# Low halves of the weight units: four GpSimd operations of 256 columns in place of one of 1024

### What does this kernel compute?

```python
def cross_attention(q_in, kv_in, wq, bq, wk, bk, wv, bv, wo, bo, bias_k, bias_v):   # 16 heads of 128
    qh, kh, vh = q_in @ wq + bq, kv_in @ wk + bk, kv_in @ wv + bv
    kh, vh = one_more_key(kh, bias_k), one_more_key(vh, bias_v)
    weights = softmax(qh @ kh.T / sqrt(128))
    return (weights @ vh) @ wo + bo

x = x + self_attention(layernorm(x))                 # heads of 16, mask
x = x + narrow_cross_attention(layernorm(x), ctx)    # heads of 16, mask
x = x + gelu_tanh(layernorm(x) @ w1 + b1) @ w2 + b2
for i in (1, 2):
    x = x + cross_attention(layernorm(x), ctx, ...)
x = x + gelu(layernorm(x) @ w_fc1 + b_fc1) @ w_fc2 + b_fc2
```

### Which lines change?

The subtraction that makes the low half of a unit is cut by columns into four operations of 128 x 256, one behind the other, with no wait between them. The signal that the low half is there is still given once, by the last of the four, so its waiters wait for the whole unit as before. The 39 units of GpSimd are changed; the five of VectorE, the low half of the context (one operation of 128 x 512, line 474) and all else stay.

```diff
+LO_PIECES = 4
...
                     pool.wait_ge(unit_hi.sem, unit_hi.after(key[0]))
-                    pool.tensor_tensor(lo[:, :], raw(key[0])[:, :], hi[:, :].bitcast(F32), ALU.subtract).then_inc(unit_lo[False].sem, 1)
+                    for first in range(0, UNIT, UNIT // LO_PIECES):
+                        part = slice(first, first + UNIT // LO_PIECES)
+                        last = pool.tensor_tensor(lo[:, part], raw(key[0])[:, part], hi[:, part].bitcast(F32), ALU.subtract)
+                    last.then_inc(unit_lo[False].sem, 1)
```

### What does the profiler show before the change?

One profiled execution on the slowest core, in us unless ns is written; L12 is line 12 of the kernel. 1 busy time (PEld: TensorE's weight loads), 2 busy tenths in 40 slices (PEclk: granted clock), 3 DMA queues, 4 the chain that ended last, 5 costly groups with the idle time before them and its releaser, 6 DMA issues.

```text
span 222.7 us, 4383 instructions; the slowest of 8 cores (219.0 to 222.7 us)
## 1 busy us (share of the span) xinstructions
PE 201.2 (90%) x1709; PEld 189.2 (85%) x1709; DVE 142.3 (64%) x331; ACT 136.7 (61%) x274; POOL 105.6 (47%) x62
## 2 busy tenths in 40 slices
PE   1786986998998998999999999999999999988994
PEld 1674975997987997998898999997999999887993
DVE  3182976458889677899465565618577656547681
ACT  2338239735476836975669867788536988751830
POOL 4355745951404183499504456438950268126400
PEclk9966799699999999999999999999999999999999
DMA  5993899400493235386810623225371232000001
GB/s 114 182 305 131 149 349 274 176 3 0 88 377 103 80 109 191 118 227 195 271 43 1 191 96 113 78 97 188 116 245 38 79 113 79 0 3 0 1 3 47
DMA packets 8437, 27.70 MB, mean 124 GB/s; under 512 B 928, under 2 KB 2144, under 8 KB 8416
## 3 DMA queue, kind: packets, MB, share of 16 engines
q1 hardware_dynamic: 8368, 27.39, 40.8%
q10 hardware_dynamic: 48, 0.02, 0.0%
HBM read 27.13 MB, written 0.28 MB: 123 GB/s over the span
## 4 chain that ended last, share of the span: by engine, by line
PE 61%; DMA 12%; ACT 9%; DVE 7%; POOL 5%; issue 2%; SPq 2%; DVEq 0%; ACTq 0%
PE fill L254 28%; PE acc L254 14%; PE C L993 7%; DMA heads<-in_cT 5%; DMA stage<-in_w_units 5%; POOL ring_lo L471 4%; PE S L972 4%; ACT ring_hi L516 3%; PE C L922 2%; PE fill L930 2%; ACT scores L557 2%; PE PT L982 1%; PE PT L910 1%; DVE z L661 1%; DMA bv_scratch<-bv_raw 1%
## 5 line engine op out<-in xcount | busy, mean ns | idle before, releaser
L471 POOL TENSOR_TENSOR ring_lo<-stage,ring_hi 128x1024 fp32r<-128x1024 f32 x39 | 94.4, 2435 | 91.4 <-ACT ring_hi L516 91.3
L516 ACT ACTIVATE ring_hi<-stage 128x1024 fp32r<-128x1024 f32 x44 | 45.8, 1062 | 11.2 <-DMA stage<-in_w_units 11.1
L254 PE MATMUL fill<-hT_hi,ring_hi 128*128 128x256 f32 x108 | 32.6, 306 | 3.2 <-POOL ring_lo L471 2.5
L254 PE MATMUL fill<-hT_hi,ring_lo 128*128 128x256 f32 x108 | 30.5, 287 | 0.0
L254 PE MATMUL fill<-hT_lo,ring_hi 128*128 128x256 f32 x108 | 29.1, 292 | 0.0
L777 DVE SCALAR_TENSOR_TENSOR ctxT_lo<-C,small_sb,ctxT_hi 128x256 fp32r<-128x256 f32 x32 | 14.0, 479 | 18.9 <-ACT ctxT_hi L595 18.9
L254 PEld LDWEIGHTS fill<-hT_hi,ring_hi 128*128 128x128 f32 x108 | 21.1, 196 | 5.0 <-POOL ring_lo L471 2.7
L574 ACT ACTIVATE kT_early<-fill,bk_rel 128x256 f32<-128x256 f32 x28 | 11.7, 471 | 18.2 <-PE fill L254 18.2
L254 PEld LDWEIGHTS fill<-hT_hi,ring_lo 128*128 128x128 f32 x108 | 21.2, 196 | 0.0
L254 PE MATMUL fill<-ring_hi,c_hi 128*128 128x256 f32 x68 | 20.8, 306 | 0.0
L254 PEld LDWEIGHTS fill<-hT_lo,ring_hi 128*128 128x128 f32 x108 | 20.2, 195 | 0.3
(11 more groups left out here) (109 smaller groups left out, 493.4 us busy)
## 6 DMA issues: line engine op xcount, KB each, us to landing
stage<-in_w_units SPq DMA_DIRECT2D x44, 512.0 KB, 4.3
bv_rel<-bv_scratch SPq DMA_DIRECT2D x4, 512.0 KB, 6.1
rows_sb<-in_rows SPq DMA_DIRECT2D x1, 896.0 KB, 12.8
x_sb<-in_x SPq DMA_DIRECT2D x1, 256.0 KB, 2.7
heads<-in_cT SPq DMA_DIRECT2D x1, 256.0 KB, 11.9
out<-x_sb SPq DMA_DIRECT2D x2, 128.0 KB, 1.8
small_sb<-in_small SPq DMA_DIRECT2D x1, 188.0 KB, 3.7
masks<-in_masks SPq DMA_DIRECT2D x1, 160.0 KB, 10.7
```

The costliest lines, as they stand in the source:

```text
L254: done = pe.matmul(out, weights(a, part), moving(b, part), start=(first and n == 0), stop=(last and n == len(products) - 1))
L471: pool.tensor_tensor(lo[:, :], raw(key[0])[:, :], hi[:, :].bitcast(F32), ALU.subtract).then_inc(unit_lo[False].sem, 1)
L516: act.activation(unit(u)[0][:, :], raw(u)[:, :], ACT.Copy).then_inc(unit_hi.sem, 1)
```

### What were the times without the change?

| | |
|---|---|
| median of 3 runs (lowest to highest) | 226.01 us (224.54 to 226.05) |
| profiled execution: its own time | 224.49 us |
| span of the profiled core 4 (all cores) | 222.7 us (219.0 to 222.7) |
| TensorE matmuls, busy | 201.2 us, 90% of the span |
| VectorE / ScalarE / GpSimd, busy | 142.3 / 136.7 / 105.6 us |
| GpSimd's low halves | 94.4 us in 39 operations, 2435 ns each |
| idle time of GpSimd ahead of them | 91.4 us, 91.3 of it until ScalarE's high half was there |
| the chain that ended last | TensorE 61%, DMA 12%, ScalarE 9%, VectorE 7%, GpSimd 5% |

### What was expected?

The prediction took TensorE, busy for 90% of the span, to bound the kernel. It added 0.9 us, less a little taken up by TensorE's fillings: 226.01 + 0.8 = 226.8 us, range 225.0 to 229.0.

### Did it help?

Change in run time: +1.7%.

The changed kernel took 229.26 us (median of 4 runs, 228.60 to 229.68) where the kernel before took 225.41 us (4 runs): a ratio of 1.0167, with a 95% interval from 1.0106 to 1.0229. Measured again beside the experiments it came to 1.0034 (0.9990 to 1.0079) on one chip and to 1.0097 (1.0056 to 1.0138) on another. The three measurements give 0.3 to 1.7% slower, and the interval of the lowest one alone still holds no change. The ratios leave out runs in which one half of the chip ran slower and runs over 1.5% above the fastest of the same kernel, and as the latter are the upper runs of a kernel whose own time scatters, the medians over all runs lie further apart: 226.90 us beside 225.09 us in the second measurement, 227.11 us beside 224.78 us in the third.

A forecast was written before the change was run, and what follows sets the result against it.

The forecast's parts named there:

- this stretch as the one that counts: 95 to 103 us, three units in a row ahead of the layer norm's power: 3 x 0.3 = 0.9 us straight to the end.
- The cost of an added operation: Each added GpSimd operation costs 0.1 us: 0.3 us a unit, 12 us of busy time over 39 units.
- The way to a clearly slower kernel: On GpSimd, 0.25 us per added operation, 0.75 us a unit: about 230.3 us; chance 0.13 for slower by over 1%.
- The step that failed outright: At the three units in a row, 0.9 us reaches the end, less what TensorE's fillings take up: 0.8 us added.
- nearly all the rest lands in idle time: GpSimd's added 12 us of busy time falls nearly all in its idle time, except at the three units in a row.
- GpSimd's own slack ahead of the third norm: Layer norm at 84 us has 0.71 us of slack; only at 0.25 us an operation does it lose 0.8 us.
- the slack was called enough: GpSimd idled 0.70 us before the norm's power; two units ahead take 0.6 us more, which just fits.
- the first unit's delay vanishes in the start: The first unit's 0.3 us vanishes in the wait for the context's load, which sets the chain until 16 us.

### Why was the prediction wrong: the right place, each operation too cheap, and a pause that halves TensorE's clock?

**The main cause** of the slower kernel is the row of three low halves (units) that GpSimd makes right ahead of the fourth layer norm. The norm's power operations stand behind them in GpSimd's list, and TensorE has no fillings left while it waits. In four pieces the three units took 9.38 us in place of 8.12, which delays every core by 1.28 us, and the pause of TensorE that comes of it cost some cores a further 1.43 us at a lower clock. With these three alone cut, and the other 36 whole, the kernel took 226.82 us beside 224.89 us, a ratio of 1.0084; with the other 36 cut and these three whole the ratio was 1.0002 (0.9968 to 1.0037). The prediction had named this stretch as the one that counts, and that held.

**The cost of an added operation was mis-sized.** It was put at 0.1 us, from the 0.15 us that an operation costs beside its columns, less 0.05 us of overlap with the one before. It measured 0.14 us (0.13 us when units were cut in two). The overlap was as assumed, but a piece of 256 columns took 0.74 us and not 0.15 + 256 x 0.0022 = 0.71. The stretch lost 1.28 us where 0.9 us were predicted. The way to a clearly slower kernel that the prediction named, 0.25 us for an operation, isn't what happened.

**The step that failed outright** was that the delay goes to the end once, as it is, less a little that TensorE's fillings take up. The fillings took up nothing: in the kernel before they reached right up to the norm's transposes. TensorE ran dry for 1.3 us there, and on some cores its granted clock then fell to 0.50, the 1.2 GHz level, so that 36 matmuls took 6.09 us in place of 4.66. In the three profiles that had this pause of 1.3 us in full it happened on 15 of 24 cores: 3 of 8 in the first profile of the change, 5 of 8 with the three units alone, 7 of 8 in a later profile of the change. What decides which cores are hit isn't shown. In five profiles without it (the kernel before twice, the other 36 cut, the ten units of the start cut, the pause filled) it happened on none of 40. With the change whole and the pause filled by eleven unused transposes, all eight cores took 50.8 us from the fourth norm to the fifth, where the cores that lost clock took 52.3, and the ratio to the kernel before was 1.0057. The change without them, never measured beside it, had 1.0167, 1.0097, and 1.0034 on a chip whose TensorE was granted 0.81 of full speed there; so the gain from the transposes is shown by the stretch, and the ratios alone don't show it. The prediction looked at busy time and waits alone.

**That nearly all the rest lands in idle time** held but for two small terms. From the second norm to the third every core lost 0.31 us, and it comes through VectorE. The second of its two operations there on a whole unit has two inputs in SBUF, as GpSimd's have, and falls beside GpSimd's. The trace shows the two taking turns: VectorE's ended 1.1 us after the GpSimd operation that was running when it started, in both kernels, and GpSimd's next operation took 1.0 us longer than its like (3.39 us in place of 2.4 in the kernel before, 1.72 us in place of 0.74 in the changed one). So VectorE's took 1.31 us in the kernel before and 1.73 us in the changed one, as GpSimd's unit ahead of it ended 0.42 us later (1.45 us with units cut in two, where the stretch was 33.43 us). VectorE's timeline in the profile before (core 4) has the first line, and that in the profile after (core 2) the others:

```profile
79.30 1.31 DVE L654 TENSOR_TENSOR ring_lo<-stage,ring_hi 128x1024 fp32r<-128x1024 f32 x1
...
80.44 0.69 DVE L757 TENSOR_TENSOR v<-fill,bv_rel 128x512 f32<-128x512 f32 x1 [0.65 <-PE fill L255]
81.26 1.73 DVE L658 TENSOR_TENSOR ring_lo<-stage,ring_hi 128x1024 fp32r<-128x1024 f32 x1
82.91 0.41 DVE L748 TENSOR_TENSOR ctxT_lo<-fill,ctxT_hi 128x256 fp32r<-128x256 f32 x1
```

The Trainium skill, "GPSIMD Engine Reference", section "Specifications", says that GpSimd shares its SBUF interfaces with VectorE and contends with VectorE's instructions that have two SBUF inputs; this trace agrees, with 1.73 us for what took a median of 1.22 us. VectorE's next operation, the low half of an attention result (82.91 us), stands behind it, and TensorE's last matmuls ahead of the norm wait for that, as the chain of core 2 has it:

```profile
81.26 1.73 DVE ring_lo L658
82.99 0.34 DVE ctxT_lo L748
83.33 0.04 issue
83.38 1.09 PE acc L255 x7
```

GpSimd's own slack ahead of the third norm, 0.71 us, was enough: 0.18 us of it were left. At the fifth norm, where the slack was called enough (0.70 us for 0.6 us), the two units took 0.86 us more (5.62 us in place of 4.76), and the stretch that ends there grew by 0.12 us. At the sixth no core lost anything that shows.

**That the first unit's delay vanishes in the start** can't be told finer than the start's own scatter: with only the ten units of the start cut the ratio was 0.9961. On the mean of the cores the second norm was reached at 48.3 us in the three profiles with uncut units there, and at 48.5 us in the six with units cut in four there.

**The sizes add up for a core, less well for the time.** The forecast was 226.8 us, with a range from 225.0 to 229.0. The first measurement, 229.26 us, lies above it; the later ones, 226.90 and 227.11 us, lie within it, so part of the first miss may be the scatter of few runs. The slowest core of the first profile after ended 5.0 us behind the slowest of before: 2.0 us of start, 0.3, 1.3, and 1.5 us in the stretch of the lower clock. Of these the 2.0 us are the scatter of the start, which picks the slowest core anew in each run. The change itself costs 1.65 us, and 1.43 us more where the clock falls: 1.7 to 3.1 us. By the ratios, the measured 2.2 us of the third measurement lies within, the 0.8 us of the second, at the clock of 0.81, below, and the 3.8 us of the first, from three and four runs, above, with an interval of 2.4 to 5.2 us. What the first measurement has beyond 3.1 us is put down to that scatter, which is argued and not shown.

### What carries over to other kernels?

Cutting an operation of GpSimd without moving its signal only adds fixed costs, here 0.14 us a piece; to price it, look for the places where units stand in a row ahead of something that a layer norm waits for, and count those first; the others cost 0.4 us in all here. When a delay makes TensorE run dry, price the pause twice: once for its length, and once for the lower clock behind it, which cost another 1.4 us here and was bought back with eleven unused transposes. When the metric is the slowest of eight cores, compare stretches between marks that all cores have: they agreed within 0.1 us here, where whole runs scattered by 2 us.

### What did the runs show of the hardware that was not expected?

- A pause of TensorE of 1.3 us was followed by the 1.2 GHz level on 15 of 24 cores, for 36 matmuls some 1.4 us in all; which cores it hit changed from profile to profile of the same kernel.
- One chip granted TensorE 0.81 of full speed on all eight cores, between its two levels, for some 15 us on cores 0 to 3 and 9 to 11 us on cores 4 to 7, with matmuls 0.133 us apart in place of 0.12, in both profiles taken there (units in four and in two pieces). With four pieces TensorE's pause was then 0.36 to 0.81 us in place of 1.3.
- GpSimd's pieces also changed how long VectorE waited: in the row of three units its whole-unit operation took 2.32 us in the kernel before, and in the changed one the longest of the five took 1.81 us on any core. It gained nothing, since the norm waited for GpSimd anyway. Of GpSimd's 8.12 us for the three whole units some 1.0 us is this turn of VectorE's: the third unit took 3.42 us, the others 2.4 us each.
